# Query stage and first attention as one program per engine; finished batches of the second attention moved to token tiles inside its loop

## The edit

The query stage is no block of its own any more: its transfers, statistics, normalisation, transposes and projections stand at the head of each engine's program in `attention0_block`, and use that block's PSUM. Statistics are prepared for eight batches at a time, before groups 0, 1, 3 and 5 of four batches. ScalarE now writes the high half of the queries from PSUM with the bias and VectorE the low half; GpSimd splits no queries and clears the buffers instead. The factor 1/4 of the scores is in the deviation (`q_sd` times 16 under the root) and in the bias. Weights and context are loaded and split while the query loop runs.

```diff
+        def q_bank(g, c):
+            return ps_g[g % 2][:, c * 512:c * 512 + QB * S]
         @block.sync
         def _(sp):
+            sp.dma_start(ident[:, :], ident_dram).then_inc(wq_loaded, 16)
+            for j in range(XG):
+                of_j = slice(j * XB, (j + 1) * XB)
+                sp.dma_start(x[:, of_j, :], x_dram[of_j].rearrange("b s d -> s b d")).then_inc(x_loaded[j], 16)
+                if j == 0:
+                    sp.dma_start(wq[:, :, :], wq_dram).then_inc(wq_loaded, 16)
+                    sp.dma_start(bq[:, :], bq_dram).then_inc(wq_loaded, 16)
             sp.dma_start(wk_raw[:, :, :], wk_dram).then_inc(wk_loaded, 16)
...
+            for g in range(QG):
+                store_q(g)
+                if g == 4:
+                    sp.wait_ge(q_stored[0], 32 * 3)
+                    load_q(0)
+            for j in two:
+                sp.wait_ge(q_stored[j], 32 * QG // 2)
...
         @block.gpsimd
+            for j in two:
+                nc.gpsimd.memset(ctx_t[j][:, :, NK:NKE], 0.0).then_inc(cleared, 1)
+            for j in three:
+                nc.gpsimd.memset(ks[j][:, :, :].bitcast(F32), 0.0).then_inc(cleared, 1)
...
+            pool.wait_ge(cleared, 9)
             load_ctx(pool, 0)
             load_ctx(pool, 1)
...
         @block.vector
+            dve.wait_ge(wq_loaded, 48)
+            nc.vector.tensor_scalar(bq[:, :], bq[:, :], DK ** -0.5, None, ALU.mult).then_inc(bq_ready, 1)
+            def prepare(j):
+                dve.wait_ge(x_loaded[j], 16)
+                for b in range(j * XB, (j + 1) * XB):
+                    nc.vector.bn_stats(stats[:, b, :], x[:, b, :]).then_inc(measured, 1)
...
+                nc.vector.tensor_scalar(q_sd[:, of_j], q_mv[:, of_j, 1], EPS, float(DK), ALU.add, ALU.mult
+                                        ).then_inc(var_ready, 1)
+                dve.wait_ge(sd_ready, j + 1)
+                nc.vector.reciprocal(q_rstd[:, of_j], q_sd[:, of_j]).then_inc(rstd_ready, 1)
...
+            for g in range(QG):
+                for j in PREPARED.get(g, ()):
+                    prepare(j)
+                for k in range(QB):
+                    normalise(g * QB + k)
+                if g >= 1:
+                    q_lower(g - 1)
+            q_lower(QG - 1)
...
         @block.scalar
+            for g in range(QG):
+                for j in PREPARED.get(g, ()):
+                    deviations(j)
+                for k in range(QB):
+                    copy_normed(g * QB + k)
+                    if k == 1 and g >= 1:
+                        q_upper(g - 1)
+                if g == 5:
+                    act.wait_ge(wk_loaded, 16)
+                    nc.scalar.copy(wk_s[0][:, :, :], wk_raw[:, :, :]).then_inc(w_high, 1)
+                    act.wait_ge(cleared, CLEARED)
+                    split_ctx(0)
...
+            q_upper(QG - 1)
...
         @block.tensor
+            pe.wait_ge(wq_loaded, 48)
+            for g in range(QG):
+                for k in range(QB):
+                    transpose_normed(g * QB + k)
+                    if k == 1 and g >= 1:
+                        project_q(g - 1)
+            project_q(QG - 1)
             pe.wait_ge(cleared, CLEARED)
...
             pe.wait_ge(w_low, 2)
+            pe.wait_ge(q_low, DC * QG)
```

```diff
+            sp.dma_start(gate[:, :, :], gate_dram).then_inc(loaded, 16)
+            sp.dma_start(lower[:, :], lower_dram.partition_broadcast(P)).then_inc(loaded, 16)
+            def move(b):
+                sp.wait_ge(x_ready, b + 1)
+                for rows, k, of_k in token_pieces(b):
+                    if k >= 4:
+                        sp.wait_ge(measured, k - 3)
+                    sp.dma_start(acc[of_k, k, :], x[rows, b, :]).then_inc(moved[k % 4], 16)
...
                 for c in range(NCH):
                     if exists(b + 1):
                         stack_k(b + 1, c)
+                if exists(b - 1):
+                    move(b - 1)
+            move(NB - 1)
...
+            def measure(k):
+                dve.wait_ge(moved[k % 4], 16 * moves(k))
+                nc.vector.bn_stats(acc_stats[:, k, :], acc[:, k, :]).then_inc(measured, 1)
...
+                    if h == 7:
+                        for k in tiles_ended(b - 2):
+                            measure(k)
+            for k in tiles_ended(NB - 1):
+                measure(k)
...
-def tokens_block(nc, x, acc, x_s, comb, ident, x3_dram, gate_dram, lower_dram):
+def tokens_block(nc, acc, x_s, comb, ident, stats, gate, lower):
...
-            sp.dma_start(x3_dram.rearrange("(b s) d -> s b d", s=S), x[:, :, :]).then_inc(x_loaded, 16)
...
-            sp.wait_ge(x_loaded, 16)
-            sp.dma_start(acc[:, :, :], x3_dram.rearrange("(t p) d -> p t d", p=P)).then_inc(x_loaded, 16)
...
-            dve.wait_ge(x_loaded, 32)
-            for k in range(TT):
-                nc.vector.bn_stats(stats[:, k, :], acc[:, k, :]).then_inc(stats_done, 1)
```

More of the change, by code:

```diff
@@ L89, in recycle @@
     Memory.in_use.clear()
[L92 to L232, removed]
-                for c in range(nch):
-                    bank = ps_q[(gp * nch + c) % 4]
-                    for k in range(DC):
-                        ins = nc.tensor.matmul(bank[:, 0:G * S], wq[:, k, c * P:(c + 1) * P], xg[gp][:, k, :],
-                                               start=(k == 0), stop=(k == DC - 1))
-                    ins.then_inc(q_done, 1)
[L240 to L244, removed]
-                    for c in range(DC):
-                        ins = nc.tensor.transpose(ps_t[k % 2][:, c * S:(c + 1) * S], xn[k % 2][:, c * P:(c + 1) * P],
-                                                  ident[0:S, 0:S])
-                    ins.then_inc(t_done, 1)
-                    if k == 1 and not (isinstance(g, int) and g == 0):
-                        project(g - 1, None, 1 - gp)
-            pe.wait_ge(loaded, 16 * n_loads)
-            peeled(nc.tensor, NB // G, group)
-            project(NB // G - 1, None, 1)
@@ L256, in attention0_block @@
-def attention0_block(nc, x, ident, ctx_dram, wk_dram, wv_dram, wo_dram, bk_dram, bv_dram, bo_dram, q_dram,
-                     stats):
+def attention0_block(nc, x, ident, x_dram, ident_dram, ctx_dram, wq_dram, wk_dram, wv_dram, wo_dram, bq_dram, bk_dram,
+                     bv_dram, bo_dram, q_dram, stats):
     H, PAIRS, DK, VN = 16, 8, 16, 32
@@ L262, in attention0_block @@
     PARTS_Q = (0, 1, 0)
+    QB, XB = 4, 8
+    QG, XG = NB // QB, NB // XB
+    PREPARED = {0: (0,), 1: (1,), 3: (2,), 5: (3,)}
     with ExitStack() as ctx:
@@ L288, in attention0_block @@
         o_t = m.sb("o_t", [P, DC, S])
+        wq = m.sb("wq", [P, DC, D])
+        bq = m.sb("bq", [P, DC])
+        q_mv = m.sb("q_mv", [S, NB, 2])
+        q_sd = m.sb("q_sd", [S, NB])
+        q_rstd = m.sb("q_rstd", [S, NB])
+        xn = [m.sb(f"xn{j}", [S, D]) for j in two]
+        xg = [m.sb(f"xg{j}", [P, DC, QB * S]) for j in two]
+        q_s = [[m.sb(f"q_s{j}_{i}", [P, DC, QB * S], F32R) for i in two] for j in two]
         ps_e = [m.ps(f"ps_e{j}") for j in two]
@@ L305, in attention0_block @@
         m_loaded = [m.sem(f"m_loaded{j}") for j in two]
-        CLEARED = 13
+        x_loaded = [m.sem(f"x_loaded{j}") for j in range(XG)]
+        (wq_loaded, bq_ready, measured, aggregated, var_ready, sd_ready, rstd_ready, xn_ready, xt_done, xg_ready, qp_done,
+         q_high, q_low) = (
+            m.sem(n) for n in ("wq_loaded", "bq_ready", "measured", "aggregated", "var_ready", "sd_ready", "rstd_ready",
+                               "xn_ready", "xt_done", "xg_ready", "qp_done", "q_high", "q_low"))
+        q_stored = [m.sem(f"q_stored{j}") for j in two]
+        CLEARED = 14
         V_STEPS = {3: 0, 4: 1, 6: 2}
@@ L348, in stack_k_high, with store_q @@
                         sp.dma_start(dst, src).then_inc(k_high_stacked[b % 3], 16)
+            def store_q(g):
+                for i, ready in enumerate((q_high, q_low)):
+                    sp.wait_ge(ready, DC * (g + 1))
+                    sp.dma_start(q_dram[i].rearrange("(c p) t -> p c t", p=P)[:, :, g * QB * S:(g + 1) * QB * S],
+                                 q_s[g % 2][i][:, :, :].bitcast(F32)).then_inc(q_stored[g % 2], 16)
+            for g in range(QG):
[5 more added lines that the diff above has]
+                sp.wait_ge(q_stored[j], 32 * QG // 2)
             for b in range(-2, NB):
-                if b % 2 == 0 and exists(b + 2):
+                if b % 2 == 0 and b >= 0 and exists(b + 2):
                     load_q((b + 2) // 2)
@@ L357, in _ @@
         def _(pool):
+            for j in two:
+                nc.gpsimd.memset(ctx_t[j][:, :, NK:NKE], 0.0).then_inc(cleared, 1)
+            for j in three:
+                nc.gpsimd.memset(ks[j][:, :, :].bitcast(F32), 0.0).then_inc(cleared, 1)
+            for j in two:
+                nc.gpsimd.memset(v[j][:, :, :, :], 0.0).then_inc(cleared, 1)
+            for j in two:
```

(150 more changed lines are left out.)

7 lines of the change are left out of this document (2 added, 5 removed).

## What the kernel has to compute

```python
x = x + _L0_xattn_ref(_layernorm(x), ctx_1024, ctx_1024, ...)   # 16 heads of 16, 361 context rows
x = x + _L0_ffn_ref(_layernorm(x), ...)                          # 8 experts, one per token
x = x + _L1_xattn_ref(_layernorm(x), ctx_1024, ...)              # 8 heads of 64
x = x + _L1_ffn_ref(_layernorm(x), ...)                          # 32 experts, 8 per token, and a shared one

# in _L0_xattn_ref
q = _split_heads(Q @ Wq.T + bq)
k = _split_heads(K @ Wk.T + bk)
scores = jnp.einsum('bhqd,bhkd->bhqk', q, k) / jnp.sqrt(D_K)
# in _L1_ffn_ref
flat = hidden_states.reshape(-1, d)
scores = jax.nn.sigmoid(flat @ gate_w.T)
```

## Where the time went without the edit

| what | value |
|---|---|
| time, median of 3 | 2666.02 us (2664.59 to 2666.86) |
| profiled execution, its own time | 2665.78 us |
| its span in the profile | 2664.1 us |
| mean granted TensorE clock | 0.935 |
| busy share PE, DVE, ACT, POOL | 89%, 63%, 44%, 46% |
| 1640 to 1650 us (second attention) | PE 10.00, DVE 5.83, POOL 6.03 us busy, clock 1.00 |
| 1650 to 1660 us | PE 9.64, DVE 6.21, POOL 8.66 us busy, clock 1.00 |
| 1690 to 1700 us (tokens) | PE, DVE, ACT and POOL 0.00 us busy, clock 0.50 |
| copies of keys `a_ks<-a_kt_s`, 90 KB, issue to landing | 3.0 us (median) |

### Its profile

How to read it: one execution, slowest core, us unless ns; L and a number is a source line. 1 busy time by engine, 2 the same in 40 slices (tenths; PEclk the granted TensorE clock), 3 DMA queues, 4 the chain that set the end, 5 groups by cost and what they waited for, 6 DMA issues and landing times. The chain is left out here.

```text
span 2664.1 us, 52486 instructions
## 1 busy us (share of the span) xinstructions
PE 2359.5 (89%) x18157; PEld 2096.7 (79%) x18157; DVE 1677.9 (63%) x3949; ACT 1159.4 (44%) x2307; POOL 1213.8 (46%) x1181
## 2 busy tenths in 40 slices
PE   4399999997359995999999999259999999999999
PEld 2278888886359994888888888159999999999998
DVE  6477777776648874766766766355555555555555
ACT  1045555554247763555555555133333333333332
POOL 2445444443520005778778776133343333333333
PEclk9689999998579997999999999659999999999999
DMA  3345555552246643232233222300000000000001
GB/s 106 109 110 119 118 118 116 118 113 98 75 164 232 239 165 106 69 74 72 71 73 73 71 71 52 100 18 13 18 12 17 18 12 18 12 18 12 18 12 50
DMA packets 142806, 205.12 MB, mean 77 GB/s; under 512 B 43236, under 2 KB 123948, under 8 KB 137004
## 3 DMA queue, kind: packets, MB, share of 16 engines
q1 hardware_dynamic: 123116, 167.00, 23.0%
q0 software_dynamic: 19520, 35.91, 4.9%
HBM read 109.76 MB, written 26.87 MB: 51 GB/s over the span
## 5 line engine op out<-in xcount | busy, mean ns | idle before, releaser
L1969 POOL TENSOR_TENSOR e_hid_s<-e_hid,e_hid_s 128x512 fp32r<-128x512 f32 (+1 forms) x231 | 271.7, 1176 | 537.5 <-ACT e_hid_s L2029 537.5
L1998 DVE TENSOR_TENSOR e_hid<-e_sg,e_ps_u 128x512 f32<-128x512 f32 (+1 forms) x231 | 145.7, 631 | 385.3 <-ACT e_sg L2022 320.7
L865 POOL TENSOR_SCALAR a_prob<-a_prob,a_row_inv 100x361 f32<-100x361 f32 x256 | 307.8, 1204 | 139.4 <-DVE a_row_inv L913 132.0
L61 PE MATMUL e_ps_g<-all_x_s,e_w_s 128*128 128x512 f32 (+1 forms) x1386 | 325.4, 370 | 30.9 <-POOL e_w_s L1961 30.9
L1982 DVE SCALAR_TENSOR_TENSOR all_acc<-e_ps_d,e_wt,all_acc 128x256 f32<-128x256 f32 x825 | 343.0, 475 | 1.5 <-PE e_ps_d L61 1.5
L61 PEld LDWEIGHTS e_ps_d<-e_w_s,e_hid_s 128*128 128x128 f32 x2475 | 325.3, 190 | 12.5 <-POOL e_hid_s L1969 2.4
L61 PE MATMUL e_ps_d<-e_w_s,e_hid_s 128*128 128x256 f32 x2475 | 332.6, 282 | 1.8 <-POOL e_hid_s L1969 1.8
L61 PE MATMUL e_ps_u<-all_x_s,e_w_s 128*128 128x512 f32 (+1 forms) x1386 | 320.7, 366 | 0.0
L436 DVE TENSOR_REDUCE a_neg_max<-a_ps_e 100x1 f32<-100x361 f32 x512 | 248.1, 526 | 71.3 <-PE a_ps_e L619 70.4
L61 PEld LDWEIGHTS e_ps_g<-all_x_s,e_w_s 128*128 128x128 f32 x1386 | 240.9, 190 | 54.4 <-POOL e_w_s L1961 31.0
L2029 ACT CAST e_hid_s<-e_hid 128x512 fp32r<-128x512 f32 (+1 forms) x231 | 132.9, 575 | 339.5 <-DVE e_hid L1998 225.5
(11 more groups left out here) (219 smaller groups left out, 4330.4 us busy)
## 6 DMA issues: line engine op xcount, KB each, us to landing
w_w<-in_w SPq DMA_DIRECT2D x40, 1024.0 KB, 7.1
a_ks<-a_kl SPq DMA_DIRECT2D x256, 90.5 KB, 2.1
a_ks<-a_kt_s SPq DMA_DIRECT2D x256, 90.2 KB, 3.0
e_w<-in_we SPq DMA_DIRECT2D x33, 384.0 KB, 3.0
a_ctx<-in_ctx POOLq DMA_DIRECT2D x32, 361.0 KB, 3.7
a_ks<-a_kt_s POOLq DMA_DIRECT2D x128, 90.2 KB, 2.9
a_ctx<-in_ctx SPq DMA_DIRECT2D x32, 361.0 KB, 3.4
a_qs<-q_parts SPq DMA_DIRECT2D x96, 100.0 KB, 4.2
```

The source lines that it names most:

```text
L61: ins = nc.tensor.matmul(out, x, y, start=first and n == 0, stop=last and n == len(parts) - 1)
L865: nc.gpsimd.tensor_scalar(prob[n % 6][:, 0:NK], prob[n % 6][:, 0:NK], row_inv[:, b % 2, h:h + 1], None, ALU.mult).then_inc(n_ready, 1)
L1969: nc.gpsimd.tensor_tensor(hid_s[q][1][:, 0:cols], hid[q][:, 0:cols], hid_s[q][0][:, 0:cols].bitcast(F32), ALU.subtract).then_inc(hid_low, 1)
L1998: nc.vector.tensor_tensor(hid[q][:, 0:cols], sg[q][:, 0:cols], ps_u[q][:, 0:cols], ALU.mult).then_inc(hid_ready, 1)
```

## Timing with the edit

New time over old: 0.9729, so faster.

The changed kernel takes 2592.78 us (median of 4, 2591.40 to 2594.13) against 2665.31 us: 72.5 us less. The ratio is 0.9729, 95% interval 0.9718 to 0.9741. The forecast was 2587 us, with 2570 to 2606 as the range. The two profiled executions took 2665.78 and 2591.40 us, so the traces lie 2 us further apart than the medians.

The account below looks back on a forecast made before the run. The forecast summed shortened gaps where TensorE has nothing to multiply, with both attentions' loops unchanged and TensorE's work bounding the query loop: 2666 - 40 (start) - 39 (tokens) = 2587 us, range 2570 to 2606 us.

Parts of the forecast that it names:

- Tokens: Between the second attention's last sum and the first normalised token tile: normalisation at 1692 us instead of 1730.78, 39 us less.
- the copy: Behind the second attention's last sum: moving the last batch to its token tile, about 3.0 us by the 90 KB copies.
- No charge for the loop: Second attention's loop: 56 more copies and 25 more statistics on VectorE, about six tenths busy, cost nothing.
- the way to a slower kernel: Second attention: 25 statistics each wait about 3.3 us for copies and hold TensorE, 82 us, giving 2669 us; slower 0.02.
- Start: Up to the first attention's first key projection: 15 + 42 + 10 + 5 = 72 us against 112.62, about 40 us less.
- TensorE's own work bounds the loop: Query loop: TensorE's work of 30.9 + 11.4 = 42.3 us stays the same and bounds it.
- three exposed preparations of statistics: Query loop, between groups: 2.71 us of statistics plus a ScalarE round trip each, 3.5 us exposed, some 10 us in all.
- the upper side of the range: Query loop: longer bubbles there would bring the time towards 2606 us.
- The first transpose: Start of the query stage: data at 9.05 us, statistics 2.71 us, aggregation and query weights' load; first transpose at 15 us.
- the last evacuation and the bias product: Behind the query loop, ahead of the first key projection: 5 us.
- the lower end of its range: Whole kernel: a higher granted clock once the gaps are gone would bring the time towards 2570 us.

## Afterwards

### Why the prediction was right in size, and which term was off

The forecast was 2587 us, the result 2592.8 us. The gain has two causes, and each was shown by a kernel that has it alone: with only the batches moved to token tiles inside the second attention's loop the kernel takes 39.4 us less, with only the query stage joined to the first attention 31.9 us less, and with both 72.5 us less, where the two add up to 71.3.

- **Tokens, forecast 39 us: right, term by term.** What stood between the second attention and the token tiles was a store of all of `x`, its load as tiles and 8.26 us of statistics, 44.95 us in all. What stands there now is the last batch's copy, one statistic and the aggregation: 5.86 us. The last copy's tile was measured 2.50 us after the sum had ended (1651.23 to 1653.73 us), where 3.0 us had been set for the copy.
- **No charge for the loop: right.** The forecast put nothing down for 56 copies and 25 statistics, and named as the way to a slower kernel that the statistics wait for their copies and hold TensorE. The step of two batches is 39.91 us against 39.98 before, and from its first sum to its last the loop takes 601.7 us against 604.9, and 601.8 with this half alone. TensorE is busy for 99.3 of the 100 us from 1500 us on and VectorE for 68.4, so the statistics found free time on VectorE.
- **Start, forecast 40 us, measured 26.9 us at the first key projection: the step that failed is the cost of waits in the query loop.** The forecast held that TensorE's own work bounds the loop, set 10 us for three exposed preparations of statistics, 3.5 us each, and nothing for other waits: 52 us in all. The loop took 63.5 us, and TensorE stood for 24.9 us of it. The preparations cost it 7.5 us (beside GpSimd's clears), 5.4 and 5.4 us, and 6.5 us went in short waits between them. Longer bubbles in this loop had been named as the upper side of the range. Such waits stood in the old loop, too: it took 51.9 us with 12.0 us of standing, though all statistics had been taken ahead of it. The other terms held. The first transpose came at 17.15 us, where 15 had been set: VectorE began at 10.04 us, once the query biases had landed, and ScalarE loaded a table for 1.28 us ahead of the first root. For the last evacuation and the bias product 5 us had been set without a row; it took 85.69 - 80.63 = 5.1 us.
- **Where the start's 26.9 us come from.** They do not come from beginning on a quarter of the batches: that brought the first transpose 12.2 us forward, the longer loop took 11.6 us of it back, and the query loop ends at 80.63 us instead of 81.26. They come from the stretch behind the loop, which was 31.4 us and is 5.1 us, since block boundary, clears, loads and splits no longer stand there; TensorE's wait ahead of the bias product fell from 27.3 to 2.4 us. This division is read from the two traces; no kernel has one of the two parts alone.
- **What filled the 24.9 us.** Two causes were found and tried. The statistics of the next eight batches stood ahead of the normalisations of a group, not under a projection, and TensorE stood 5.43 us for them each time ahead of groups 3 and 5 (groups of four batches, counted from 0). With the statistics behind these normalisations TensorE stood for 18.0 us and the key projection started 7.4 us earlier; the kernel took 2586.0 us, a ratio of 0.9702 to the kernel before instead of 0.9729. The other cause is GpSimd's clears: beside them three normalisations of group 1 took 5.00 us. With each clear started beside a statistic instead, they took 0.37 us each and the first projection started 3.9 us earlier, but alone this moved the key projection by 1.5 us and the time not at all (2592.1 us). Both edits together took the standing to 15.2 us and the key projection to 75.64 us. Their ratio, 0.9701, is no better than with the statistics moved alone, so what the clears add is seen in the trace and not in the time. Of the 14.9 us by which the waits exceeded the forecast, 9.6 were thus explained and taken back. Of the 15.2 us left, 4.8 stand ahead of group 6, where four normalisations took 4.47 us beside GpSimd's splits of the weights and the first context; the rest are shorter waits for VectorE's normalisations. Neither was tried.
- **What came back by luck.** The start alone missed by 13 us and the total by 6, since the profiled executions show some 9 us of gains that the sum did not have. From the first key projection to the first finished batch it took 66.1 us before and 62.1 us after. Of these 4.0 us, 1.7 lie in TensorE's wait for the first copied keys (9.89 us before, 8.22 after, both at a granted clock of 0.50). The other 2.3 us lie behind the first scores, where TensorE is busy for 44.4 us at a mean clock of 0.81 before and for 42.4 us at 0.89 after. The forecast had a higher clock only as a reason for the lower end of its range; that the clock is the cause is read from the traces and was not tested. A further 2 us lie in the last output projection of the second attention, 3.71 us at clock 0.50 before and 1.94 us at 1.00 after. They hang on neither half: VectorE waited 5.52 us for it before and 3.54 us after and with each half alone, but 5.44 us again in the changed kernel with only the statistics of the query loop moved.

A store that stands late in the transfer queue was a third suspect, since ScalarE waited 3.2 us for one at the end of the query loop. With the statistics moved ScalarE waited for no store there any more, and TensorE's wait behind the loop was 1.6 us instead of 2.35, so in the changed kernel the store cost about 0.7 us at most. To move the load of the queries behind the last stores, on top of both edits, left that 1.6 us as it was. With the clears moved alone, ScalarE's wait was 4.5 us and TensorE's 3.6, which is a part of why that edit was worth so little.

### What to carry to other kernels

A barrier's price is the idle stretch around it, and it can be summed from the timeline: what must still happen behind the last producer is the new gap. That sum held within a microsecond for the tokens, where the moved work fell to engines with time to spare. Beginning a stage earlier is worth nothing by itself when the stage then stands for its inputs: here 12.2 us of head start left 0.6 us at the loop's end. Where a join moves work into a loop, read first how long the old loop stood and not only how long its bounding engine was busy. Then ask of each piece under whose time it lies: statistics put ahead of what feeds TensorE stood for 5.43 us, the same statistics behind it for 2.96 us. And look at what runs beside it on the engine that was idle: clears on GpSimd slowed the very VectorE operations that the loop waited for.

### What the runs showed of the hardware

A normalisation of 100x256 (a tensor_scalar from SBUF to SBUF) takes about 0.37 us with GpSimd idle. Beside GpSimd's clears of 2x2888 it took until the clear in progress had ended: in the changed kernel two ended at 24.68 and 27.27 us, the clears at 24.52 and 27.12 us, and three normalisations took 5.00 us. Statistics of the same rows were not held: eight took 2.70 us beside a clear and 2.71 without one. The Trainium skill, "SBUF — State Buffer", section "Who interferes with whom", says that VectorE and GpSimd share one pair of ports, that it is taken for a whole instruction, that a tensor_scalar in a two-port mode contends for it and an instruction with one SBUF input outside these modes does not; the trace agrees in what was held and what was not. In which mode an instruction ran no row shows. The kernel before has the same, unnoticed: four normalisations beside GpSimd's splits of the queries took 4.21 us.

Single steps of TensorE vary between kernels that do the same work, in part with the granted clock. In the changed kernel a group's query projection took 2.88 us in a stretch at full clock (1.00) and 5.15 and 5.31 us in stretches at 0.55 and 0.54; the last output projection of the second attention took 1.94 us at 1.00 and 3.71 us at 0.50. But the first query projection took 4.85 us in a stretch that the profile shows at 1.00, too, so the clock as shown does not account for every such step. A difference of 2 us between such kernels is put down to a cause only where a wait in the rows shows it.
